# First attention rebuilt: row maxima two units ahead, one visit a unit for the V product, sums and transposes, copies on ScalarE, additions on GpSimd

## The chip, the cores and the metric

The kernel runs on 1 core of a Trainium2 chip. The metric is the device time of one execution in microseconds (us): the median of 3 runs was 1559.59 us (1556.98 to 1560.7). Beside these runs one execution was profiled; its rows are the ones shown here.

## The reference

Two cross attentions and an MLP, all in float32. Only the first attention is touched by the change. Its core is:

```python
h = jnp.concatenate([x, latents], axis=1)
q = (latents @ q_w + q_b).reshape(b, k_len, NH, DH)
kv = (h @ kv_w + kv_b).reshape(b, p + k_len, NH, DH, 2)
kmat, v = (kv[..., 0], kv[..., 1])
attn = jnp.einsum('bkhd,bnhd->bhkn', q, kmat) / DH
full_mask = jnp.concatenate([attention_mask.astype(bool), jnp.ones((b, k_len), bool)], axis=-1)
attn = jnp.where(full_mask[:, None, None, :], attn, -jnp.inf)
attn = jax.nn.softmax(attn.astype(jnp.float32), axis=-1).astype(q.dtype)
attn_out = jnp.einsum('bhkn,bnhd->bkhd', attn, v).reshape(b, k_len, H)
attn_out = attn_out @ out_w + out_b + residual
```

There are 8 batches, 256 latent rows, 512 keys (256 of the context and the 256 latents), 16 heads of 32. An MLP with an RMS norm and a second attention with 16 heads of 16 follow.

## The kernel before, in words

`program` runs `attention0`, `mlp` and `attention1` one after the other, with a barrier between them. `attention0` works in 32 **units** (8 batches of 4): a unit is 4 heads, 128 columns of the projections. All engines walk the same list of stages, which `step` writes out by hand, and wait on semaphores. The stages of unit u, with the line of TensorE (PE) in the profile:

- **K**, **Q**, **V**, **OUT** (L34 to L36): projections in three products of split operands (high and low parts), 12 matmuls each. ScalarE (ACT, L394) takes the high part of K or Q out of PSUM into `srcA`, VectorE (DVE, L440) the low part. V goes out by a copy on DVE (L445).
- **STACK**: the SP queue issues twelve DMAs (L234) that lay high and low parts one above the other in `QKS`, in one of four slots.
- **S** (L306, two matmuls a head): scores with queries on partitions, only for their row maxima, which DVE reduces (L449).
- **M** (L317): the maxima of the unit's 4 heads are transposed, negated (L455, DVE) and sent by DMA as one more row of `QKS`.
- **ST** (L333, four matmuls a head in two PSUM banks): scores with keys on partitions, the maximum already subtracted. ACT takes the exponential into `PT` (L405).
- **AV** (L353) and the sums (L357): V product and row sums, after the halves of `PT` were added up twice on DVE and GpSimd (POOL) by `add_up` (L245), two heads each. All of it goes to one PSUM bank, `OBANK`.
- **N**: reciprocal (L463) and product (L465) on DVE, then the high part (L410, ACT) and the low part (L468, DVE) of the output.
- **HT**, **HL**: the next batch's rows are loaded by SP (L544) and split (L386 on ACT, L434 on DVE), in the first unit of a batch.

In step u, PE works on ST(u), on AV(u-1) in three visits (after ST 0, ST 1 and ST 3), on S of unit u+1 from head 1 on and head 0 of unit u+2, and on Q and K of unit u+3. PSUM banks 3 to 6 (`GEN`) go round among all of S, Q, K, V, OUT and M.

## Time and profile before

| | us |
|---|---|
| median of 3 runs | 1559.59 |
| the profiled execution, its own time | 1556.16 |
| its span, first to last instruction | 1554.3 |
| first attention, start to end | 0 to 631.86 |

PE is busy 87% of the span, DVE 59%, ACT 42%, POOL 38%. PE's busy time is made of records whose ends are modelled and overlap by some 0.16 us; how long a group of matmuls holds PE is the time from its start to the start of the next group. PEclk is the granted clock: 1.0 is 2.4 GHz and 0.5 is 1.2 GHz.

### The profile page before, as it was taken

How to read it: one execution, taken by the hardware profiler on the slowest of the kernel's cores; microseconds unless marked ns; L12 is line 12 of the kernel's file. 1: busy time of each engine (PE TensorE's matmuls, PEld its weight loads, DVE VectorE, ACT ScalarE, POOL GpSimd, SP SyncE). 2: the span in 40 equal slices, each digit the busy share in tenths (PEclk: the TensorE clock that was granted, in tenths of full speed). 3: DMA queues.
4: the chain of work that ended last, by engine and by line, in shares of the span. 5: the costliest groups of instructions: out<-in, count | busy, mean ns of one | idle time of the engine just before them, and what ended most of it. 6: DMA issues, size and time to landing. Idle time of an engine off the chain costs nothing. (4 is left out here: it accounts for less than half of the span.)

```text
span 1554.3 us, 20676 instructions
## 1 busy us (share of the span) xinstructions
PE 1351.0 (87%) x7712; PEld 889.0 (57%) x7712; DVE 913.1 (59%) x1144; ACT 649.5 (42%) x1174; POOL 583.4 (38%) x576
## 2 busy tenths in 40 slices
PE   5898989989898974399999999956999998999983
PEld 3676766667676752287888888842444443444331
DVE  5487878787787866313232321146777766777750
ACT  3233334333333322244333322213776766677771
POOL 3143434333443424254100101043467646657533
PEclk9899999999999977599999999976999999999996
DMA  5433433343333320430202001027464565554421
GB/s 188 106 91 89 113 97 89 103 112 94 99 96 90 90 62 14 155 135 28 82 1 82 0 4 51 0 86 130 68 130 112 95 128 111 88 136 84 105 64 56
DMA packets 71475, 134.58 MB, mean 87 GB/s; under 512 B 17944, under 2 KB 23456, under 8 KB 71376
## 3 DMA queue, kind: packets, MB, share of 16 engines
q1 hardware_dynamic: 62864, 123.15, 32.4%
q0 software_dynamic: 8224, 9.52, 2.2%
q8 instruction: 62, 1.02, 0.3%
q10 hardware_dynamic: 288, 0.59, 0.1%
q14 instruction: 37, 0.30, 0.1%
HBM read 56.65 MB, written 13.21 MB: 45 GB/s over the span
## 5 line engine op out<-in xcount | busy, mean ns | idle before, releaser
L1298 DVE TENSOR_REDUCE a_mx<-ps 128x2 f32<-128x1024 f32 x256 | 308.7, 1222 | 108.8 <-PE ps L1196 108.8
L1260 ACT ACTIVATE a_PT<-ps 128x512 f32<-128x512 f32 x512 | 272.5, 595 | 106.5 <-PE ps L1216 106.2
L245 POOL TENSOR_TENSOR a_PT<-a_PT 128x256 f32<-128x256 f32 (+1 forms) x128 | 148.8, 1191 | 294.0 <-PE ps L353 294.0
L1216 PE MATMUL ps<-a_QKS 49*128 49x512 f32 x512 | 197.7, 462 | 21.1 <-DMA a_QKS<-a_mrow 12.4
L1196 PE MATMUL ps<-a_QKS 48*128 48x512 f32 x512 | 197.9, 480 | 16.4 <-DMA a_QKS<-a_srcM 12.1
L842 DVE TENSOR_TENSOR m_g_lo<-m_g,m_g_hi 128x512 fp32r<-128x512 f32 x64 | 46.8, 731 | 265.5 <-ACT m_g_hi L788 265.0
L1216 PEld LDWEIGHTS ps<-a_QKS 49*128 49x128 f32 x512 | 82.7, 189 | 181.2 <-ACT a_PT L1260 120.5
L449 DVE TENSOR_REDUCE a_mx<-ps 128x1 f32<-128x512 f32 x256 | 163.3, 679 | 31.6 <-PE ps L306 31.2
L405 ACT ACTIVATE a_PT<-ps 128x512 f32<-128x512 f32 x256 | 137.7, 593 | 75.9 <-PE ps L333 74.2
L1226 PE MATMUL ps<-a_PT,a_V 128*32 128x512 f32 x1024 | 138.9, 615 | 0.2 <-ACT a_PT L1260 0.2
L784 ACT ACTIVATE m_g<-ps,m_b_col 128x512 f32<-128x512 f32 x64 | 44.1, 689 | 222.8 <-PE ps L36 222.7
L245 DVE TENSOR_TENSOR a_PT<-a_PT 128x256 f32<-128x256 f32 (+1 forms) x128 | 117.6, 977 | 6.5 <-PE ps L353 6.5
L394 ACT ACTIVATE a_srcA<-ps,a_bias 128x256 fp32r<-128x256 f32 x64 | 37.0, 582 | 176.4 <-PE ps L36 89.9
L333 PE MATMUL ps<-a_QKS 98*128 98x256 f32 x512 | 86.4, 292 | 21.0 <-DMA a_QKS<-a_mrow 18.4
L34 PE MATMUL ps<-m_nT_hi,m_W_hi 128*128 128x512 f32 x256 | 101.0, 395 | 2.5 <-DVE m_nT_lo L836 1.6
L34 PE MATMUL ps<-a_hT_hi,a_W_hi 128*128 128x256 f32 (+1 forms) x256 | 87.9, 343 | 17.4 <-DVE a_hT_lo L434 17.2
L34 PE MATMUL ps<-m_W_hi,m_g_hi 128*128 128x512 f32 x256 | 100.5, 392 | 2.4 <-DVE m_g_lo L842 2.4
L35 PE MATMUL ps<-m_nT_lo,m_W_hi 128*128 128x512 f32 x256 | 100.4, 392 | 0.0
L36 PE MATMUL ps<-m_nT_hi,m_W_lo 128*128 128x512 f32 x256 | 100.4, 392 | 0.0
L36 PE MATMUL ps<-m_W_hi,m_g_lo 128*128 128x512 f32 x256 | 99.7, 389 | 0.0
L35 PE MATMUL ps<-m_W_lo,m_g_hi 128*128 128x512 f32 x256 | 99.6, 389 | 0.0
L333 PEld LDWEIGHTS ps<-a_QKS 98*128 98x128 f32 x512 | 78.6, 196 | 35.1 <-DMA a_QKS<-a_mrow 23.4
(139 smaller groups left out, 2614.0 us busy)
## 6 DMA issues: line engine op xcount, KB each, us to landing
a_QKS<-a_srcM SPq DMA_DIRECT2D x128, 128.0 KB, 5.1
a_QKS<-a_srcA SPq DMA_DIRECT2D x126, 96.0 KB, 2.1
a_QKS<-a_srcB SPq DMA_DIRECT2D x126, 96.0 KB, 2.2
a_QKS<-a_srcC SPq DMA_DIRECT2D x126, 96.0 KB, 2.2
a_stage<-hT SPq DMA_DIRECT2D x32, 256.0 KB, 3.0
...
a_recips<-recips_rows POOLq DMA_DIRECT2D x32, 256.0 KB, 3.8
```

The lines of the kernel that those rows point to most:

```text
L34: pe.matmul(out, w_hi, m_hi, start=first, stop=False)
L35: pe.matmul(out, w_hi, m_lo, start=False, stop=False)
L36: return pe.matmul(out, w_lo, m_hi, start=False, stop=last)
L245: eng.tensor_tensor(PT[:, head, 0:n], PT[:, head, 0:n], PT[:, head, n:2 * n], ALU.add).then_inc(step_sem, 1)
L333: mm = pe.matmul(psum[:, p % ST_BANKS, k * LAT:(k + 1) * LAT], QKS[0:98, slot, x, LAT + kt * P:LAT + (kt + 1) * P], QKS[0:98, slot, x, 0:L ...
L405: act.activation(PT[:, h % PT_HEADS, half * BANK:(half + 1) * BANK], psum[:, p % ST_BANKS, :], ACT.Exp, scale=SCALE).then_inc(exp_done, 1)
L449: dve.tensor_reduce(mx[:, q, x:x + 1], psum[:, GEN[(n + q) % len(GEN)], :], AX_X, ALU.max).then_inc(gen_released, 1)
L1196: mm = pe.matmul(psum[:, bank + x % 2, :], QKS[rows, slot, pair, q * P:(q + 1) * P], QKS[rows, slot, pair, L:2 * L], start=True, stop=True)
L1216: pe.matmul(psum[:, bank, :], QKS[rows, slot, pair, L + kt * P:L + (kt + 1) * P], QKS[rows, slot, pair, 0:L], start=True, stop=True).then_ ...
L1226: mm = pe.matmul(psum[j * ROWS:(j + 1) * ROWS, OBANK, :], V[:, b % 2, 2 * x + g // 2, g % 2, j, :], PT[:, x, j, :], start=(x == 0), stop=( ...
L1260: act.activation(PT[:, kt, 2 * a + pair, :], psum[:, c.piece % ST_BANKS, :], ACT.Exp, scale=SCALE).then_inc(ring_done, 1)
L1298: dve.tensor_reduce(mx[:, v % 2, q, pair:pair + 3:2], psum[:, bank:bank + 2, :], AX_X, ALU.max).then_inc(gen_released, 1)
```

## The change

One list `WALK` replaces the turns. In step u PE begins with AV(u-1) in one visit, then SUM(u-2), then M(u+1); then for each head j come ST(u, j), S(u+2, j) and one projection (`fill`): K(u+3), Q(u+3), and V or OUT. All four S of a unit are now two units ahead. S has two banks of its own (3 and 4), and each S waits until the one before is reduced (`s_released`); K, Q, V and OUT alternate in banks 5 and 6; M shares the three banks of ST. DVE reduces a head's maxima in one instruction of 1024 columns instead of two of 512. ACT copies V, negates M and copies `OBANK` out to `raw` (**OC**), so that N works in SBUF. All additions go to POOL, whose casts and mask DMAs go away: the stack is now six DMAs a unit on SP, with the weights' columns reordered so that 128 partitions lie in the order of the stack. N(u-2) stands behind K(u+3), and its low part (NS) behind Q(u+3). The row stage has three buffers instead of two, and all four HT of a batch stand together. At the start K comes ahead of Q, and all of S(1) stands before step 0. The last unit's sums are made on PE without additions.

```diff
-    GEN = (3, 4, 5, 6)
+    S_BANK = 3
+    X_BANKS = (5, 6)
     OBANK = 7
     PT_HEADS = 2 * HPG
...
-        PROLOGUE = [("HL", 0, 0), ("HL", 0, 1), ("HT", 0, 0), ("HL", 0, 2), ("HT", 0, 1), ("HL", 0, 3),
-                    ("HT", 0, 2), ("HT", 0, 3), ("Q", 0, 0), ("K", 0, 0), ("STACK", 0, 0),
-                    ("HL", 1, 0), ("HL", 1, 1), ("Q", 1, 0), ("K", 1, 0), ("V", 0, 0), ("V", 0, 1)]
-        PROLOGUE += [("S", 0, j) for j in range(HPG)] + [("M", 0, 0), ("STACK", 1, 0)]
-        PROLOGUE += [("Q", 2, 0), ("K", 2, 0), ("V", 0, 2), ("V", 0, 3), ("S", 1, 0), ("STACK", 2, 0)]
-
...
+        PROLOGUE = [("K", 0, 0), ("Q", 0, 0), ("STACK", 0, 0), ("K", 1, 0), ("Q", 1, 0), ("STACK", 1, 0)]
+        PROLOGUE += [("S", 0, j) for j in range(HPG)] + [("M", 0, 0), ("K", 2, 0), ("Q", 2, 0), ("STACK", 2, 0)]
+        PROLOGUE += [("V", 0, 0), ("V", 0, 1)] + [("S", 1, j) for j in range(HPG)]
+        PROLOGUE += [("HL", 1, ft) for ft in range(STAGES)]
+
+        def step(u):
+
+            g, b = u % FT, u // FT
+            project = u + 3 < UNITS
+            out = [("AV", u - 1, 0)] * (u > 0) + [("SUM", u - 2, 0)] * (u > 1)
+            out += [("OC", u, 0)] * (u > 0) + [("M", u + 1, 0)] * (u + 1 < UNITS)
+            fill = {0: [("K", u + 3, 0), ("Q", u + 3, 0), ("V", b, 2), ("V", b, 3)],
+                    1: [("K", u + 3, 0), ("Q", u + 3, 0), ("OUT", b - 1, 0), ("OUT", b - 1, 1)],
+                    2: [("K", u + 3, 0), ("Q", u + 3, 0), ("V", b + 1, 0)],
+                    3: [("K", u + 3, 0), ("Q", u + 3, 0), ("V", b + 1, 1)]}[g]
             for j in range(HPG):
...
-                out += [("ST", lu, j)]
-                if not (first and lu == 0):
-                    out += [("AV", lu - 1, x) for x in ((0,), (1,), (), (2,))[j]]
-                if j < 2 and g == 1 and not (first and b == 0):
-                    out += [("OUT", b - 1, j)]
-                if j == 3 and lu + 1 < units:
-                    out += [("M", lu + 1, 0)]
-                if j == 3 and g == 0 and more:
-                    out += [("HT", b + 1, 0), ("HT", b + 1, 1), ("HL", b + 1, 2), ("HL", b + 1, 3)]
-                u, part = lu + 1 + (j + 1) // HPG, (j + 1) % HPG
-                if u < units:
-                    out += [("S", u, part)]
-                out += [("ADD", lu - 1, 0)] * (j == 1 and not (first and lu == 0))
-                out += [("Q", lu + AHEAD, 0)] * (j == 1 and project)
-                out += [("K", lu + AHEAD, 0)] * (j == 2 and project)
-            out += [("N", lu - 1, 0)] * (not (first and lu == 0))
...
+                out += [("ST", u, j)] + [("S", u + 2, j)] * (u + 2 < UNITS)
+                for kind, v, x in fill[j:j + 1]:
+                    there = {"V": v < B, "OUT": v >= 0}.get(kind, project)
+                    out += [(kind, v, x)] * there
+                if j == 0 and u > 0:
+                    out += [("ADD", u - 1, 0), ("ADD", u - 1, 1)]
+                if j == 0 and u > 1:
+                    out += [("N", u - 2, 0)]
+                if j == 1 and u > 1:
+                    out += [("NS", u - 2, 0)]
+                if j == 1 and u > 0:
+                    out += [("ADD", u - 1, 2)]
+                if j == 1 and project:
+                    out += [("STACK", u + 3, 0)]
+                if j == 2 and u > 0:
+                    out += [("ADD", u - 1, 3)]
+            if g == 0 and b + 1 < B:
+                out += [("HT", b + 1, ft) for ft in range(FT)]
+                out += [("HL", b + 1, ft) for ft in range(STAGES, FT)]
             if g == 0:
-                out += [("HT", b + 1, 2), ("HT", b + 1, 3)] * more
...
+                if kind == "S":
+                    ends[kind, v] = c.s
+                if kind in ("Q", "K", "V"):
+                    ends[kind, v] = c.x - 1
+            return out
+
+        WALK = counted(PROLOGUE + [s for u in range(UNITS) for s in step(u)] + TAIL)
+
+        def x_bank(c):
+            return X_BANKS[c.x % 2]
+
...
+                    if kind == "V":
+                        act.wait_ge(x_filled, c.x + 1)
+                        act.activation(V[:, v % 2, x, :], psum[:, x_bank(c), :],
+                                       ACT.Copy).then_inc(x_released[c.x % 2], 1)
...
+                    if kind == "M":
+                        act.wait_ge(ring_filled, c.piece + 1)
+                        if v > 0:
+                            act.wait_ge(max_loaded, 16 * v)
+                        act.activation(mrow[:, :], psum[0:HPG, c.piece % ST_BANKS, 0:LAT], ACT.Copy,
+                                       scale=-1.0).then_inc(ring_done, 1)
...
+                    if kind == "OC":
+
+                        cols = slice(0 if v <= UNITS else LAT, 2 * LAT if v > 1 else LAT)
+                        act.wait_ge(outs_done, min(v, UNITS))
+                        if v > 1:
+                            act.wait_ge(sums_done, v - 1)
+                        if v > 2:
+                            act.wait_ge(o_lo, v - 2 if v <= UNITS else v - 3)
+                        act.activation(raw[:, v % 2, cols], psum[:, OBANK, cols], ACT.Copy).then_inc(o_copied, 1)
...
                     if kind == "S":
-                        for q in range(QT):
-                            dve.wait_ge(gen_filled, t * PER_TURN + n + q + 1)
-                            dve.tensor_reduce(mx[:, q, x:x + 1], psum[:, GEN[(n + q) % len(GEN)], :], AX_X,
-                                              ALU.max).then_inc(gen_released, 1)
...
+                        dve.wait_ge(s_filled, c.s + 1)
+                        dve.tensor_reduce(mx[:, v % 2, :, x], psum[:, S_BANK:S_BANK + QT, :], AX_X,
+                                          ALU.max).then_inc(s_released, 1)
...
+                        sums = raw[:, v % 2, LAT:2 * LAT]
+                        outs = raw[:, (v + 1) % 2, 0:LAT]
+                        dve.wait_ge(o_copied, v + 2)
+                        dve.reciprocal(sums, sums).then_inc(recip_done, 1)
+                        dve.wait_ge(recip_done, v + 1)
+                        dve.tensor_tensor(outs, outs, sums, ALU.mult).then_inc(o_scaled, 1)
+                    if kind == "NS":
+                        dve.wait_ge(o_hi, v + 1)
+                        dve.scalar_tensor_tensor(out=OT_lo[:, g, :], in0=raw[:, (v + 1) % 2, 0:LAT],
...
+                if kind == "ADD":
+                    head = (HPG * v + x) % PT_HEADS
+                    pool.wait_ge(outs_done, v + 1)
+                    pool.tensor_tensor(PT[:, head, 0:2 * LAT], PT[:, head, 0:2 * LAT],
+                                       PT[:, head, 2 * LAT:4 * LAT], ALU.add).then_inc(half_added, 1)
+                    pool.wait_ge(half_added, HPG * v + x + 1)
+                    pool.tensor_tensor(PT[:, head, 0:LAT], PT[:, head, 0:LAT], PT[:, head, LAT:2 * LAT],
+                                       ALU.add).then_inc(added, 1)
...
+                n = FT * v + ft
+                if n >= STAGES:
+                    sp.wait_ge(ht_lo, n - STAGES + 1)
...
+                        for use in end[1:]:
+                            wait_released(sp, use)
+                        if v < RING:
+                            sp.wait_ge(fixed_rows, v + 1)
+                        else:
+                            sp.wait_ge(ring_filled, end[0])
+                        for r, q_src, k_src in ((1, src_hi, src_lo), (2, src_lo, src_hi)):
+                            rows = slice(r * D, (r + 1) * D)
+                            sp.dma_start(QKS[rows, slot, :, 0:LAT].bitcast(F32),
+                                         q_src[:, 0:LAT].bitcast(F32)).then_inc(stack_loaded[slot], 16)
+                            sp.dma_start(QKS[rows, slot, :, LAT:QK].bitcast(F32),
+                                         k_src[:, LAT:QK].bitcast(F32)).then_inc(stack_loaded[slot], 16)
+                        sp.dma_start(QKS[0:D, slot, :, :].bitcast(F32),
+                                     src_hi[:, :].bitcast(F32)).then_inc(stack_loaded[slot], 16)
+                        sp.dma_start(QKS[96:97, slot, :, LAT:QK].bitcast(F32),
+                                     mask_d[v // FT]).then_inc(stack_loaded[slot], 16)
...
+    def by_dim(w):
+        return w.reshape(*w.shape[:-1], 4, 4, 32).swapaxes(-1, -2).reshape(w.shape)
```

DVE, in the step of an ordinary unit: `a_srcC` and `a_srcB` are the low parts of Q and K, the reductions are of S. Before, the chain of N stands at the step's end:

```order
L440 SCALAR_TENSOR_TENSOR a_srcC<-ps,a_bias,a_srcA 128x256 [waits a0_qk_hi]
L449 TENSOR_REDUCE a_mx<-ps 128x1 [waits a0_gen_filled] x2
L440 SCALAR_TENSOR_TENSOR a_srcB<-ps,a_bias,a_srcA 128x512 [waits a0_qk_hi]
L455 TENSOR_SCALAR a_mrow<-ps 4x256 [waits a0_max_loaded,a0_gen_filled]
L449 TENSOR_REDUCE a_mx<-ps 128x1 [waits a0_gen_filled] x2
L463 RECIPROCAL a_rsum<-ps 128x256 [waits a0_o_lo,a0_av_done]
L465 TENSOR_TENSOR a_oscaled<-ps,a_rsum 128x256 [waits a0_recip_done]
L468 SCALAR_TENSOR_TENSOR a_OT_lo<-a_oscaled,a_bias,a_OT_hi 128x256 [waits a0_o_hi]
L445 COPY a_V<-ps 128x512 [waits a0_gen_filled]
L449 TENSOR_REDUCE a_mx<-ps 128x1 [waits a0_gen_filled] x4
```

Now, `a_src_lo` with 512 columns is the low part of K, the one with 256 that of Q:

```order
L432 SCALAR_TENSOR_TENSOR a_src_lo<-ps,a_bias,a_src_hi 128x512 [waits a0_qk_hi]
L444 RECIPROCAL a_raw<-a_raw 128x256 [waits a0_o_copied]
L446 TENSOR_TENSOR a_raw<-a_raw 128x256 [waits a0_recip_done]
L438 TENSOR_REDUCE a_mx<-ps 128x2 [waits a0_s_filled]
L432 SCALAR_TENSOR_TENSOR a_src_lo<-ps,a_bias,a_src_hi 128x256 [waits a0_qk_hi]
L449 SCALAR_TENSOR_TENSOR a_OT_lo<-a_raw,a_bias,a_OT_hi 128x256 [waits a0_o_hi]
L438 TENSOR_REDUCE a_mx<-ps 128x2 [waits a0_s_filled] x3
```

Reciprocal and product moved in between the low part of K and the reduction of S(u+2, 1), and the copy of V and the additions are gone.

PE, at the beginning of a step: before, L333 is ST, L353 AV (its first and second visit's two chunks of keys), L306 S:

```order
L333 MATMUL ps<-a_QKS 128x256 [waits a0_exp_done,a0_max_loaded]
L333 MATMUL ps<-a_QKS 128x256
L333 MATMUL ps<-a_QKS 128x256 [waits a0_exp_done]
L333 MATMUL ps<-a_QKS 128x256
L353 MATMUL ps<-a_PT,a_V 32x256 [waits a0_o_scaled,a0_exp_done]
L353 MATMUL ps<-a_PT,a_V 32x256 x7
L306 MATMUL ps<-a_QKS 128x512 [waits a0_gen_released] x2
L333 MATMUL ps<-a_QKS 128x256 [waits a0_exp_done]
L333 MATMUL ps<-a_QKS 128x256
L333 MATMUL ps<-a_QKS 128x256 [waits a0_exp_done]
L333 MATMUL ps<-a_QKS 128x256
```

Now, L318 is AV, L332 the sums, L296 the transposes of M, L305 ST, L287 S. This is the second step of a batch:

```order
L318 MATMUL ps<-a_PT,a_V 32x256 [waits a0_x_released1,a0_o_copied,a0_ring_done]
L318 MATMUL ps<-a_PT,a_V 32x256 x15
L332 MATMUL ps<-a_PT,a_ones 32x256 [waits a0_added]
L332 MATMUL ps<-a_PT,a_ones 32x256 x3
L296 MATMUL ps<-a_ident,a_mx 4x128 [waits a0_ring_done,a0_s_released]
L296 MATMUL ps<-a_ident,a_mx 4x128
L305 MATMUL ps<-a_QKS 128x256 [waits a0_ring_done,a0_max_loaded]
L305 MATMUL ps<-a_QKS 128x256
L305 MATMUL ps<-a_QKS 128x256 [waits a0_ring_done]
L305 MATMUL ps<-a_QKS 128x256
L287 MATMUL ps<-a_QKS 128x512 [waits a0_s_released,a0_stack_loaded3]
L287 MATMUL ps<-a_QKS 128x512
```

AV stands once and ahead of ST, the sums and M directly behind it, and each S now waits for `s_released`; in this step AV also waits for the copy of the batch's last V (`x_released1`).

## Rows read from the trace of the kernel before

**Rows 1.** Page, part 1: busy us, share, instructions

```profile
PE 1351.0 (87%) x7712; PEld 889.0 (57%) x7712; DVE 913.1 (59%) x1144; ACT 649.5 (42%) x1174; POOL 583.4 (38%) x576
```

**Rows 2.** Stretches: length, busy PE, PEld, DVE, ACT, POOL, PEclk, DMA share, GB/s

```profile
0.00:67.81 67.81, 42.79 (x183) 32.45 (x183) 33.97 (x45) 20.59 (x27) 15.55 (x21) 0.93 0.49 143
67.81:555.45 487.64, 447.16 (x3000) 332.36 (x3000) 390.33 (x570) 172.66 (x333) 194.93 (x210) 0.96 0.37 97
555.45:631.86 76.41, 46.16 (x274) 28.48 (x274) 39.60 (x51) 14.98 (x29) 21.48 (x19) 0.73 0.13 37
```

**Rows 3.** Timeline of PE, one ordinary step: start us, duration, instruction

```profile
314.64 1.07 PE L353 MATMUL ps<-a_PT,a_V 128*32 128x256 f32 x16
315.64 0.73 PE L306 MATMUL ps<-a_QKS 97*128 97x512 f32 x2
...
318.36 0.28 PE L34 MATMUL ps<-a_hT_hi,a_W_hi 128*128 128x256 f32 x1
...
319.78 0.64 PE L333 MATMUL ps<-a_QKS 98*128 98x256 f32 x4
320.26 0.63 PE L306 MATMUL ps<-a_QKS 97*128 97x512 f32 x2
320.73 0.39 PE L34 MATMUL ps<-a_hT_hi,a_W_hi 128*128 128x512 f32 x1
...
323.50 0.64 PE L333 MATMUL ps<-a_QKS 98*128 98x256 f32 x4
324.06 0.64 PE L357 MATMUL ps<-a_PT,a_ones 128*32 128x256 f32 x8
325.26 0.38 PE L317 MATMUL ps<-a_ident,a_mx 128*4 128x128 f32 x2 [0.56 <-DVE a_mx L449]
```

**Rows 4.** Timeline of PE where a batch's first step ends

```profile
343.01 0.74 PE L333 MATMUL ps<-a_QKS 98*128 98x256 f32 x4 [1.88 <-DMA a_QKS<-a_mrow]
345.88 0.65 PE L353 MATMUL ps<-a_PT,a_V 128*32 128x256 f32 x4 [2.13 <-DVE a_oscaled L465]
```

**Rows 5.** Timeline of ACT and DVE in the step of rows 3

```profile
314.51 1.08 ACT L405 ACTIVATE a_PT<-ps 128x512 f32<-128x512 f32 x2 [1.86 <-PE ps L333]
...
323.69 0.69 ACT L394 ACTIVATE a_srcA<-ps,a_bias 128x512 fp32r<-128x512 f32 x1 [2.26 <-PE ps L36]
...
325.13 0.74 DVE L440 SCALAR_TENSOR_TENSOR a_srcB<-ps,a_bias,a_srcA 128x512 fp32r<-128x512 f32 x1
...
327.31 1.74 DVE L463 RECIPROCAL a_rsum<-ps 128x256 f32<-128x256 f32 x1
329.08 0.42 DVE L465 TENSOR_TENSOR a_oscaled<-ps,a_rsum 128x256 f32<-128x256 f32 x1
```

**Rows 6.** Groups of instructions: count, busy us, mean ns, idle before

```profile
L1298 DVE TENSOR_REDUCE a_mx<-ps 128x2 f32<-128x1024 f32 x256 | 308.7, 1222 | 108.8 <-PE ps L1196 108.8
L245 POOL TENSOR_TENSOR a_PT<-a_PT 128x256 f32<-128x256 f32 (+1 forms) x128 | 148.8, 1191 | 294.0 <-PE ps L353 294.0
L245 DVE TENSOR_TENSOR a_PT<-a_PT 128x256 f32<-128x256 f32 x64 | 44.9, 740 | 0.0
L434 DVE TENSOR_TENSOR a_hT_lo<-a_stage,a_hT_hi 128x512 fp32r<-128x512 f32 x32 | 20.6, 682 | 2.2 <-ACT a_hT_hi L386 2.0
```

**Rows 7.** DMA issues: KB each, us to landing; one issue on SP

```profile
a_QKS<-a_srcA SPq DMA_DIRECT2D x91, 96.0 KB, 2.1
a_stage<-hT SPq DMA_DIRECT2D x22, 256.0 KB, 2.9
...
344.18 0.59 SPq L234 DMA_DIRECT2D a_QKS<-a_srcC  x1
```

**Rows 8.** Stretches as in rows 2, after rows 4 and around 570 us

```profile
344.80:351.70 6.90, 5.82 (x25) 3.82 (x26) 2.67 (x5) 2.52 (x5) 0.00 (x0) 0.51 0.67 162
...
570.10:573.50 3.40, 1.32 (x13) 0.61 (x11) 3.40 (x8) 1.59 (x4) 0.00 (x0) 1.00 0.20 77
573.50:576.90 3.40, 1.56 (x5) 0.75 (x5) 2.71 (x5) 0.00 (x0) 0.00 (x0) 0.51 0.00 1
```

More of the change, by code:

```diff
@@ L71, in attention0 @@
     ST_BANKS = 3
-    GEN = (3, 4, 5, 6)
+    S_BANK = 3
+    X_BANKS = (5, 6)
     OBANK = 7
     PT_HEADS = 2 * HPG
+    STACK = 16 * 6
+    STAGES = 3
+    Q, K, V_, O_ = range(4)
     with ExitStack() as ctx:
@@ L117, in attention0 @@
         w_hi = sem("w_hi")
-        w_lo = sem("w_lo")
+        w_lo = [sem(f"w_lo{m}") for m in range(4)]
         masked = sem("masked")
@@ L184, in step @@
             if g == 0:
-                out += [("HT", b + 1, 2), ("HT", b + 1, 3)] * more
-            out += [("V", b + 1, n) for n in ((), (0,), (1, 2), (3,))[g]] * more
-            if g == 1:
-                out += [("HL", b + 2, 0), ("HL", b + 2, 1)] * (not last)
+                out += [("XB", b - 1, x) for x in range(QT)] * (b > 0)
+            if g == 1 and b + 2 < B:
+                out += [("HL", b + 2, ft) for ft in range(STAGES)]
             if g == 2:
-                out += [("XL", b, 0), ("XL", b, 1)]
@@ L191, in step @@
-            if g == 3:
-                out += [("XB", b, 0), ("XB", b, 1)]
-            return out
-        USES = {"S": QT, "Q": 1, "K": 1, "M": 1, "V": 1, "OUT": 1}
-        def counted(stages, n):
-            out = []
-            for stage in stages:
-                out.append((*stage, n))
-                n += USES.get(stage[0], 0)
-            return out, n
-        prologue, n0 = counted(PROLOGUE, 0)
-        first_turn, n1 = counted([s for lu in range(TURN) for s in step(lu, True, False)], n0)
@@ L237, in add_up @@
-        def add_up(eng, t, lv, heads, half, done):
-            first = t * (2 * TURN) + 2 * lv
-            for step_sem, before, n in ((half, None, 2 * LAT), (done, half, LAT)):
-                for k, j in enumerate(heads):
-                    head = (HPG * lv + j) % PT_HEADS
-                    if before is not None:
-                        eng.wait_ge(before, first + k + 1)
-                    eng.tensor_tensor(PT[:, head, 0:n], PT[:, head, 0:n], PT[:, head, n:2 * n],
-                                      ALU.add).then_inc(step_sem, 1)
+                out += [("XL", b, x) for x in range(QT)]
@@ L534, in _ @@
             pool.wait_ge(fixed_rows, RING)
-            walk(pool, stages)
+            for kind, v, x, c, end in WALK:
+                if kind == "ADD":
[6 more added lines that the diff above has]
+                                       ALU.add).then_inc(added, 1)
+                if kind == "XB":
+                    if v == 0 and x == 0:
+                        pool.wait_ge(bo_loaded, 16)
+                    pool.wait_ge(x_loaded[x], 16 * (v + 1))
+                    pool.tensor_tensor(xb[:, x, :], xb[:, x, :], bo[:, :], ALU.add).then_inc(bo_added, 1)
@@ L550, in stages, with load_weight @@
+            def load_weight(m, w):
+                sp.dma_start(staged(m), w.rearrange("(t p) n -> p t n", p=P)).then_inc(w_loaded[m], 16)
+            def stages(todo):
+                for kind, v, x, c, end in todo:
+                    slot = v % RING
                     if kind == "HL":
-                        load_rows(t, lv, x)
+                        load_rows(v, x)
                     if kind == "STACK":
-                        k_use = [m for k, v, _, m in todo if k == "K" and v == lv][0]
```

534 lines of the change are left out of this document (227 added, 307 removed).

## The prediction

> **What bounds the kernel now.** I read the page first: PE is busy 87% of the span, every other engine 59% or less [rows 1]. Then the stretches of the first attention, the only part that the change touches. From the start of unit 1 to that of unit 29 it takes 487.64 us, 28 units or seven batches of 69.7 us, at a mean granted clock of 0.96 [rows 2]. Then PE's timeline of a step, to price each visit from its start to the next one's start at 2.4 GHz [rows 3]: sixteen instructions of AV 1.00 (314.64 to 315.64), S 0.47, Q 1.42, K 2.77 (V and OUT have as many matmuls of 512 columns), ST 0.48 ahead of S and 0.56 ahead of a narrow visit, the sums 0.64 without the wait of 0.56 behind them. For M I take 0.2. Last the waits: once a batch, at the end of its first step, PE waits 1.88 for the row of maxima and 2.13 for the scaled output [rows 4], and then runs 6.90 us at a clock of 0.51 [rows 8]. So a batch is PE's stream, some small waits, and this one hole with a slow stretch behind it.
>
> **PE's stream after the change.** No matmul goes away. A unit has 4 x 0.48 + 4 x 0.47 + 2.77 + 1.42 + 2.0 + 0.64 + 0.2 = 10.8, and 0.1 for one change to narrow visits and back instead of three: 10.9. Four units and the six V and OUT at 2.77 make 60.2 us a batch. That is 9.5 below 69.7, and all that the change can gain in a batch: the hole is filled (the maxima are two units ahead, so neither the row nor the output is waited for), and the waits behind the sums go.
>
> **The new wait.** DVE works in order. Behind the low part of K(u+3) now stand reciprocal and product, and only then the reduction of S(u+2, 1), for which PE must wait before it may issue S(u+2, 2), since S has one pair of banks. Counted from the end of K on PE: ACT begins the high part 0.19 later (323.69 after 323.50) and takes 0.69, then DVE 0.74 for the low part, 1.74 for the reciprocal, 0.42 for the product [rows 5] and 1.22 for a reduction of 1024 columns [rows 6], together 5.0. PE meanwhile has ST, S, Q and ST: 2.85. It waits 2.15 in each unit that projects. Before, reciprocal and product stood at the end of the step, where four banks stood between S and its reduction.
>
> Now POOL adds for all four heads while the product runs in SBUF. The nearest row is the addition of 256 columns on DVE, 0.74 in the mean with POOL adding beside it [rows 6], against 0.42 for the product [rows 5]: 0.3 more; the far end is one whole addition of POOL, 1.2 [rows 6]; nothing if POOL pauses. I take 0.4, near the row, in three units of four (in the second step K is late and POOL nearly done): 1.2 a batch. With 4 x 2.15 = 8.6 that is 9.8. The Trainium skill ("SBUF — State Buffer", "Who interferes with whom") says that a DVE instruction with two SBUF inputs and a GpSimd one that reads SBUF exclude each other for a whole instruction. By that rule the product could lose the whole 1.2 in each of the three units, and a batch would be 2.4 longer.
>
> **Smaller waits.** In two steps of four nothing stands between ST 3 with its S and the next AV. Exponentials end 1.5 after ST's start (the ST that ended at 314.64 began 0.56 before, its two exponentials end at 315.59 [rows 3, 5]); PE is there after 0.95, and V's copy, now on ACT in front, adds 0.3 of its 0.6: 0.9, twice, 1.8. In the second step AV needs the copy of the V just made: 0.9. There K needs the new batch's rows. After the last V come its copy (0.8), a high part (0.55, like an exponential [rows 5]), a low part (0.68 [rows 6]), which frees one of three buffers for the fourth load, 2.9 to its landing [rows 7], then again 0.55 and 0.68: 6.2. PE reaches K after 0.9 + 2.0 + 0.6 + 0.2 + 0.1 + 0.95 = 4.8, so it waits 1.4; with 0.5 for POOL against the last low part 1.9 (bounds 1.4 and 2.5). OUT waits 0.3 for the last low part. Sum 1.8 + 0.9 + 1.9 + 0.3 = 4.9. A batch is then 60.2 + 9.8 + 4.9 = 74.9 at full clock.
>
> **The clock.** Around 570 us PE was busy 1.32 of 3.40 us at full clock, and stood at 0.51 right after [rows 8]; the hole of rows 4 did the same in each batch. The new waits of 2.15 to 2.55 are as long as either of its two parts, but they come alone, five in a batch with the one before K. Nothing in the trace shows one alone with full work on both sides, so the bounds are none and all five. I take half, 2.5. A slow stretch of 6.9 costs 3.4, less 0.4 of the small waits that it covers: 3.0. That is 7.5, and a batch is 82.4, which is 12.7 more than now; seven make +88.9.
>
> **What is hidden.** POOL's eight additions are at most 8 x 1.19 = 9.5 a unit [rows 6], from one AV until the sums a step later, some 15 us away. DVE loses 4 additions, V's copy and M, ACT gains V, M and the copy of `OBANK`; both have room. What they lose or gain costs nothing except in the chain above. The stack: six issues on SP at 0.6 move the same 12 x 96 KB. Now they begin when Q's low part is done, 5.8 after K's end; S of that unit is reached at 5.4 + 0.47 + 2.77 + 0.95 + 0.9 + 3.4 = 13.9. That leaves 8.1. A DMA of 96 KB landed 2.1 after its issue at one issue every 0.6 [rows 7], so at that rate the bytes take 12 x 0.6 + 1.5 = 8.7 at most, and less with fewer issues; I take it as just hidden, with 0 to 2 us a unit as bounds. The mask's DMA and M's row stand on the same queue and have a step's time.
> The Trainium skill ("SBUF — State Buffer", "Door 1: The DMA port swizzle") gives 189 GB/s for a DMA into 32 partitions and some 2 us fixed. By it an estimate for 1.18 MB is 8.2 us, 0.1 a unit late, 3 us in all.
>
> **Start and end.** The stretch to unit 1 is 67.81 [rows 2]. K and Q of unit 0 come about 2.5 earlier, but S(1) stands alone ahead of step 0, each head paced by 0.47 + 0.25 + 1.22 = 1.9 with PE idle in between: about 6.5 more than interleaved, one more slow stretch 3.4, and the first stack's longer way 1.5. I take +9 (bounds +2 and +13). The end is 76.41 at a clock of 0.73 [rows 2], since both engines' additions, N and the next unit wait for one another. After: step 29 17.5, AV 2, two rounds of additions on POOL 19, two visits of sums and the copies 5, two chains of N 6, OUT and its store at low clock 9: 58. I take -18 (bounds -8 and -24).
>
> **Sum.** 88.9 + 9 - 18 = +80 on the profiled execution's 1556.16: 1636. The median of the runs is 3.4 above that execution, which makes 1639; I say 1638.
>
> **Rivals.**
> - The forecast: PE waits at S(u+2, 2) in every projecting unit and about half of these waits bring the low clock. Chance 0.46, 1610 to 1665.
> - The waits are there, but the clock stays: alone they are too short. For it speaks that waits of 0.56 in every unit never brought it down, against it rows 8. A batch of 74.9 gives 7 x 5.2 + 9 - 18 = +27: 1586. Chance 0.20.
> - Every wait brings the low clock, or the stacks come late as well: 74.9 + 15 = 89.9, seven times 20.2 more, less 9: +132: 1688. Chance 0.18.
> - Faster: the wait at S(u+2, 2) isn't there or is small, because reciprocal and product have run before K's low part is due, or take less on SBUF operands. It decides below 1.5 us a unit: at that a batch is 71.2 and start and end make up for it. Against it speaks the order on DVE, where K's low part stands first, and that 1.74 is a row of the same size. With no such wait a batch is 65.1 and the whole -41: 1518. Chance 0.13, and 0.03 for no change.
>
> 0.3% of the time is about what a measurement of this kernel can tell from no change. The range 1576 to 1688 takes in the first two rivals' main part and half of the third. Faster 0.13, same 0.03, slower 0.84.
>
> **What the profile would show.** Right: between ST and S on PE a wait of 2 to 2.6 us put down to the reduction, once a unit, 27 times; a second one before K of each batch; PEclk below 0.9 in the middle stretch; POOL busy some 9 us a unit and never waited for until unit 30; no wait for the row of maxima. Wrong: if the wait at S is under 1.5, if PEclk stays at 0.96 or above, or if S of head 0 waits for the stack's DMA in each unit.

## The result and the profile after

The changed kernel takes 1676.36 us (median of 4 runs, 1669.44 to 1681.43) against 1560.14 for the kernel before: ratio 1.0745, 95% interval 1.0702 to 1.0787. It is slower by 116 us where the prediction said 80, on the forecast side and inside the range, but in the region that the prediction had given to its third rival. The profiled execution took 1675.93 us with a span of 1674.1.

The page, part 1, and below it the three stretches of the first attention that answer to [rows 2], cut again at the start of unit 1, at that of unit 29 and at the end of the attention (columns as there):

```profile
PE 1387.8 (83%) x7736; PEld 925.0 (55%) x7736; DVE 771.3 (46%) x824; ACT 692.6 (41%) x1271; POOL 630.7 (38%) x600
...
0.00:81.87 81.87, 46.51 (x189) 35.06 (x189) 34.38 (x32) 22.84 (x32) 8.80 (x9) 0.85 0.62 133
81.87:682.04 600.17, 475.86 (x2996) 365.05 (x2998) 264.91 (x289) 210.09 (x419) 243.75 (x238) 0.90 0.49 79
682.04:741.87 59.83, 44.00 (x300) 27.85 (x300) 24.27 (x23) 17.55 (x36) 26.58 (x27) 0.80 0.08 28
```

The start is 14.1 longer, the seven batches in the middle 112.5 (85.7 each where there were 69.7), the end 16.6 shorter: 110.0. The remaining 9.8 us lie behind the first attention, in code that nobody touched. DVE is busy 142 us less, as the change does, and it bought nothing.

What PE waited for, the four groups of the first attention that matter (engine, line, what was waited for: us in all, times, longest; L287 is S, L34 a K, V or OUT, L318 AV; prologue and end are in these sums):

```profile
PE ps L287 <- DVE a_mx L438: 65.6, 36, 2.7
PE ps L287 <- DMA a_QKS<-mask_rows: 44.9, 19, 7.7
PE ps L34 <- DVE a_hT_lo L420: 31.6, 8, 15.4
PE ps L318 <- ACT a_PT L375: 11.5, 16, 0.7
```

The first row is the wait that was forecast, at S of head 2. The second is the one that was forecast as "just hidden": S of head 0 waits for its stack. One step of PE shows both (start us, duration, instruction, in brackets the idle time ahead of it and what ended it):

```profile
122.55 1.93 PE L318 MATMUL ps<-a_PT,a_V 128*32 128x256 f32 x32 [0.71 <-ACT a_PT L375]
124.30 0.61 PE L332 MATMUL ps<-a_PT,a_ones 128*32 128x256 f32 x8
124.85 0.38 PE L296 MATMUL ps<-a_ident,a_mx 128*4 128x128 f32 x2
124.98 0.72 PE L305 MATMUL ps<-a_QKS 98*128 98x256 f32 x4
127.38 0.73 PE L287 MATMUL ps<-a_QKS 97*128 97x512 f32 x2 [1.68 <-DMA a_QKS<-mask_rows]
...
133.05 0.64 PE L305 MATMUL ps<-a_QKS 98*128 98x256 f32 x4
135.66 0.73 PE L287 MATMUL ps<-a_QKS 97*128 97x512 f32 x2 [1.97 <-DVE a_mx L438]
...
142.40 1.93 PE L318 MATMUL ps<-a_PT,a_V 128*32 128x256 f32 x32 [0.72 <-ACT a_PT L375]
```

And DVE between the two, the chain of which the prediction wrote, from the end of K on PE at 130.68:

```profile
131.60 0.75 DVE L432 SCALAR_TENSOR_TENSOR a_src_lo<-ps,a_bias,a_src_hi 128x512 fp32r<-128x512 f32 x1 [2.23 <-ACT a_src_hi L360]
132.27 1.74 DVE L444 RECIPROCAL a_raw<-a_raw 128x256 f32<-128x256 f32 x1
134.04 0.42 DVE L446 TENSOR_TENSOR a_raw<-a_raw 128x256 f32<-128x256 f32 x1
134.38 1.22 DVE L438 TENSOR_REDUCE a_mx<-ps 128x2 f32<-128x1024 f32 x1
```

The reduction ends at 135.60 and S starts at 135.66: 4.98 after K's end, where 5.0 was worked out. The profile counts the wait from the modelled end of ST, 0.16 later than PE could have started S (133.05 + 0.48 = 133.53); counted as the prediction counts, it is 2.13, and 2.15 was forecast. PE waits for the row of maxima nowhere in the middle stretch, and for POOL's sums nowhere in the first attention.

### The profile page after: what moved, and what is told of

Its sections match the earlier page's. It is cut to its first block and busy times, and to the rows that moved or that the text cites. A ratio compares the mean times of both kernels' runs of the same rounds, so it can differ in the third digit from the quotient of the medians.

```text
span 1674.1 us, 20129 instructions
## 1 busy us (share of the span) xinstructions
PE 1387.8 (83%) x7736; PEld 925.0 (55%) x7736; DVE 771.3 (46%) x824; ACT 692.6 (41%) x1271; POOL 630.7 (38%) x600
## 5 line engine op out<-in xcount | busy, mean ns | idle before, releaser
L1267 DVE TENSOR_REDUCE a_mx<-ps 128x2 f32<-128x1024 f32 x256 | 308.5, 1221 | 112.2 <-PE ps L1165 112.1
L491 POOL TENSOR_TENSOR a_PT<-a_PT 128x512 f32<-128x512 f32 x124 | 159.9, 1290 | 430.6 <-PE ps L318 430.6
L438 DVE TENSOR_REDUCE a_mx<-ps 128x2 f32<-128x1024 f32 x128 | 156.6, 1223 | 212.0 <-PE ps L287 210.7
L287 PE MATMUL ps<-a_QKS 97*128 97x512 f32 x256 | 93.0, 446 | 111.7 <-DVE a_mx L438 65.6
L34 PE MATMUL ps<-a_hT_hi,a_W_hi 128*128 128x512 f32 (+1 forms) x256 | 96.7, 378 | 31.8 <-DVE a_hT_lo L420 31.6
L287 PEld LDWEIGHTS ps<-a_QKS 97*128 97x128 f32 x256 | 41.7, 202 | 125.5 <-DVE a_mx L438 75.1
L360 ACT ACTIVATE a_src_hi<-ps,a_bias 128x512 fp32r<-128x512 f32 x64 | 37.1, 581 | 167.8 <-PE ps L36 159.7
L34 PE MATMUL ps<-m_nT_hi,m_W_hi 128*128 128x512 f32 x256 | 100.9, 394 | 2.5 <-DVE m_nT_lo L805 1.6
L34 PE MATMUL ps<-m_W_hi,m_g_hi 128*128 128x512 f32 x256 | 100.5, 393 | 2.4 <-DVE m_g_lo L811 2.4
L1165 PEld LDWEIGHTS ps<-a_QKS 48*128 48x128 f32 x512 | 80.9, 196 | 32.1 <-DMA a_QKS<-a_srcM 18.8
```

The lines of the kernel that those rows point to most:

```text
L34: pe.matmul(out, w_hi, m_hi, start=first, stop=False)
L287: mm = pe.matmul(psum[:, S_BANK + q, :], QKS[0:97, slot, x, q * P:(q + 1) * P], QKS[0:97, slot, x, LAT:QK], start=True, stop=True)
L438: dve.tensor_reduce(mx[:, v % 2, :, x], psum[:, S_BANK:S_BANK + QT, :], AX_X, ALU.max).then_inc(s_released, 1)
L491: pool.tensor_tensor(PT[:, head, 0:2 * LAT], PT[:, head, 0:2 * LAT], PT[:, head, 2 * LAT:4 * LAT], ALU.add).then_inc(half_added, 1)
L1165: mm = pe.matmul(psum[:, bank + x % 2, :], QKS[rows, slot, pair, q * P:(q + 1) * P], QKS[rows, slot, pair, L:2 * L], start=True, stop=True)
L1267: dve.tensor_reduce(mx[:, v % 2, q, pair:pair + 3:2], psum[:, bank:bank + 2, :], AX_X, ALU.max).then_inc(gen_released, 1)
```

## Experiments

Every change below is made to the changed kernel. "Middle" is the stretch from unit 1 to unit 29, from the start of one AV to that of the other; its waits and its low clock are read from the profiled execution, PE's gaps over 0.1 us and the time at 1.2 GHz added up. "At S head 0" counts every gap there; in six runs the first of them is put down to no DMA (0.7 to 1.9 us, in e9 10.9). "Rest" is all behind the first attention.

| run | median us | ratio to before | batch | PE waits in the middle | at S head 0 | at S head 2 | low clock | rest |
|---|---|---|---|---|---|---|---|---|
| before | 1560.1 | | 69.7 | 38 | | | 42 | 922 |
| after | 1676.4 | 1.0745 | 85.7 | 124 | 38 | 53 | 120 | 932 |
| e1 N first | 1629.0 | 1.0461 | 79.8 | 104 | 69 | 0 | 89 | 929 |
| e2 stack in two | 1618.8 | 1.0400 | 77.9 | 91 | 4 | 53 | 79 | 923 |
| e3 both | 1562.0 | 1.0030 | 70.1 | 60 | 23 | 0 | 27 | 926 |
| e4 two queues | 1634.7 | 1.0499 | 80.3 | 104 | 14 | 57 | 79 | 938 |
| e5 whole rows | 1682.1 | 1.0780 | 86.9 | 134 | 44 | 58 | 113 | 933 |
| e6 less adding | 1671.2 | one run | 84.4 | 122 | 41 | 53 | 102 | 935 |
| e7 refill | 1550.5 | 0.9934 | 68.5 | 42 | 6 | 0 | 34 | 935 |
| e8 by head | 1647.9 | 1.0563 | 81.9 | 109 | 19 | 57 | 92 | 933 |
| e9 by rows | 1995.1 | 1.2785 | 127.5 | 370 | 296 | 53 | 406 | 933 |

### e1: N ahead of the first reduction

```
             out += [("OC", u, 0)] * (u > 0) + [("M", u + 1, 0)] * (u + 1 < UNITS)
...
+            out += [("N", u - 2, 0)] * (u > 1)
             for j in range(HPG):
...
-                if j == 0 and u > 1:
-                    out += [("N", u - 2, 0)]
```

> Reciprocal and product of unit u-2 stand ahead of the first reduction of the step on DVE instead of behind the low part of K; nothing else moves. Theory (the wait at S of head 2 is DVE's order): 27 waits of 1.97 us shrink to 0.3 or less, 53 us less idle time, some 20 us less low clock with it, so 1676 becomes about 1605; the stack's waits at S of head 0 stay at 35 to 45 us. Rival (the stack sets the pace of a step and takes the time over): the waits at S of head 0 grow from 38 to about 90 us and the time stays at 1665 or more. Second rival (the reduction waits for the row or the copy instead): the wait moves to S of head 1, 1 us or more a unit.

Ratio 1.0461 (1.0423 to 1.0498): 47 us faster than the changed kernel, where the theory said 70. The wait at S of head 2 is gone from the middle, so its cause was DVE's order. But both theory and rival were half right: S of head 0 now waits in every unit, 29 times, 76.0 us with the prologue. Waits on PE in its chain:

```profile
PE ps L286 <- DMA a_QKS<-mask_rows: 76.0, 29, 7.6
```

The stack took over 30 of the 53 us. The product, now beside POOL's additions, takes 0.667 in the mean of 27 (0.444 in the changed kernel); PE does not wait for it there:

```profile
L445 DVE TENSOR_TENSOR a_raw<-a_raw 128x256 f32<-128x256 f32 x27 | 18.0, 667 | 0.9
```

### e2: the stack in two parts

```
+                if j == 0 and project:
+                    out += [("KSTACK", u + 3, 0)]
...
+                    if kind == "KSTACK":
+                        wait_released(sp, end[1])
...
+                        for r, k_src in ((0, src_hi), (1, src_lo), (2, src_hi)):
+                            sp.dma_start(QKS[r * D:(r + 1) * D, slot, :, LAT:QK].bitcast(F32),
+                                         k_src[:, LAT:QK].bitcast(F32)).then_inc(stack_loaded[slot], 16)
```

> The K part of a stack (three DMAs of 256 KB and the mask) is issued when K's low part is done, the Q part (three of 128 KB) where the whole stack stood; seven DMAs instead of six, same bytes; the rest as in the changed kernel. Theory (the stack is late because it starts late, the bytes take some 9 us at about 130 GB/s): it begins about 3.5 us earlier, the waits at S of head 0 fall from 38 to under 8 us, low clock by some 15 us, so 1676 becomes 1625 to 1635; the 27 waits at S of head 2 stay at 1.97. Rival (it is late because of what each DMA into 32 partitions costs and their number): one DMA more makes it no earlier, time 1665 to 1680.

Ratio 1.0400 (1.0343 to 1.0457), 57.6 us faster, more than the 41 to 51 expected. In the middle one wait of 3.8 us for a stack is left, after the prologue; the waits at S of head 2 stay at 1.97:

```profile
80.90:626.40 545.50, 454.48 (x2996) 351.60 (x2997) 266.77 (x289) 210.10 (x419) 249.30 (x238) 0.93 0.55 87
```

against 600.17 before the edit: 33 us less waiting, and 41 us less low clock, which is worth half, 20. So the stack's term is the one of the sum that failed.

### e3: both

```
+            out += [("N", u - 2, 0)] * (u > 1)
...
+                    out += [("KSTACK", u + 3, 0)]
...
```

> Both edits: N ahead of the first reduction, and the stack in two parts. Theory: the sum of the two, 90 us less idle time and 40 us less low clock (at half speed, worth 20): 1560 to 1575, that is, within 1% of the kernel before. Rival (each hides the other's wait, and the stack's rate is now the bound, about 11 us from K's low part to its last landing against a step of 15): waits at S of head 0 of 1 us or more a unit remain, time 1590 or more.

1562.04, ratio 1.0030 (1.0007 to 1.0054): the loss of 7.5% is gone, as the theory said, and nothing is gained. The two edits give 47.4 and 57.6 alone and 114.3 together. The rival is right in a small way: 23 us of waiting for stacks remain, in 15 units.

### e4: the largest DMA on ACT's queue

```
-                        sp.dma_start(QKS[0:D, slot, :, :].bitcast(F32),
-                                     src_hi[:, :].bitcast(F32)).then_inc(stack_loaded[slot], 16)
...
+                    if kind == "STACK":
+                        act.wait_ge(qk_hi, 2 * v + 2)
...
+                        act.dma_start(QKS[0:D, v % RING, :, :].bitcast(F32),
+                                      src_hi[:, :].bitcast(F32)).then_inc(stack_loaded[v % RING], 16)
```

> As the changed kernel, but the stack's largest DMA (384 KB, the high parts) is issued by ACT on its own queue right behind Q's high part, beside SP's five. Theory (bytes into 32 partitions at a time set the rate, not the queue): the last landing comes at most 1 us earlier, waits at S of head 0 stay at 25 us or more, time 1660 to 1678. Rival (SP's queue sets it: issues at 0.6 us and one after the other): the last landing comes 3 us earlier, these waits nearly vanish, time 1625 to 1640.

1634.66, ratio 1.0499 (1.0447 to 1.0550). By its numbers this is the rival's result, and still not its mechanism. ACT can issue 1.46 us before SP, since it needs not wait for DVE's low part, and I had left that out. Where S waits for the stack, it comes free 10.9 to 11.3 us after the first issue, as in the changed kernel (11.1 to 11.2 in most units): a second queue made the stack start earlier and not move faster.

### e5: whole rows

```
-                        for r, q_src, k_src in ((1, src_hi, src_lo), (2, src_lo, src_hi)):
...
+                        for r, src in ((1, src_lo), (2, src_lo), (0, src_hi)):
+                            sp.dma_start(QKS[r * D:(r + 1) * D, slot, :, :].bitcast(F32),
+                                         src[:, :].bitcast(F32)).then_inc(stack_loaded[slot], 16)
```

> As the changed kernel, but the stack moves in three DMAs of 384 KB whose packets are whole rows of 3 KB, instead of five with packets of 3, 2 and 1 KB; the same bytes. For that its second and third block hold the low parts of both K and Q, which leaves the products of high and low parts out and squares the low ones; its time is what counts. In the changed kernel S waits in 18 of 28 units, each time until 11.1 to 11.2 us after the stack's first issue, with the DMA engines over 90% busy. Theory (packets set it: 640 a stack before, 384 now): the last landing comes 2 us or more earlier, the waits at S of head 0 fall from 38 to under 10 us, time 1625 to 1645. Rival (bytes into 32 partitions set it): again 10.5 to 11.2 us from first issue to S, waits above 25 us, time 1660 to 1680.

1682.13, ratio 1.0780 (1.0748 to 1.0813). The theory of the packets falls: with 384 packets instead of 640 the stack is no faster, 11.7 to 11.9 us in most units. SP issues all of it in 2.7 us (from 314.82), and PE waits until 326.74, 11.9 later:

```profile
314.82 1.26 SPq L527 DMA_DIRECT2D a_QKS<-a_src_lo  x2
316.12 0.61 SPq L527 DMA_DIRECT2D a_QKS<-a_src_hi  x1
316.77 0.77 SPq L529 DMA_DIRECT2D a_QKS<-mask_rows  x1
...
326.74 0.72 PE L287 MATMUL ps<-a_QKS 97*128 97x512 f32 x2 [2.39 <-DMA a_QKS<-mask_rows]
```

### e8 and e9: the same bytes in twelve DMAs

e8:

```
+                        for j in range(HPG):
+                            for r, src in ((1, src_lo), (2, src_lo), (0, src_hi)):
+                                sp.dma_start(QKS[r * D:(r + 1) * D, slot, j, :].bitcast(F32),
+                                             src[j:P:HPG, :].bitcast(F32)).then_inc(stack_loaded[slot], 16)
```

e9, in its place:

```
+                                sp.dma_start(QKS[r * D + 8 * j:r * D + 8 * (j + 1), slot, :, :].bitcast(F32),
+                                             src[D * j:D * (j + 1), :].bitcast(F32)).then_inc(stack_loaded[slot], 16)
```

> As the run with whole rows (three blocks of 3 KB rows, low parts in two of them, which leaves the products of high and low parts out), but each block goes head by head, as in the kernel before: 12 DMAs of 96 KB, each from every fourth partition of the source into 32 partitions. There a stack landed 9.7 us after its first issue, with the DMA engines some 60% busy; the run with three DMAs took 11.7 to 11.8. Theory (the small form moves the same bytes faster, its length is 12 issues at 0.63 and 2.1 for the last): S comes free 9.7 to 10.2 us after the first issue, the waits at S of head 0 fall from 44 to under 15 us, time 1635 to 1655. Rival (here the bytes into 32 partitions take their time in any form): 11.2 us or more, time 1665 to 1685.

> As the run head by head, but each of the 12 DMAs of 96 KB takes 32 neighbouring partitions of the source into 8 partitions of the stack, all four heads of them. Theory (a DMA is the slower the fewer partitions it writes at a time): a DMA takes longer than one issue, S comes free 12 us or more after the first issue, waits at S of head 0 of 50 us or more, time 1680 or more. Rival (only size and number of the DMAs count): the same as head by head, 9.7 to 10.2 us.

e8: 1647.87, ratio 1.0563 (1.0537 to 1.0589), 34 us faster than e5 with the same bytes and nine DMAs more. In the shortest cases S comes free 9.6 to 9.7 us after the first issue, 2.7 after the last of the twelve. Six cases lie above 10: in four SP itself was held up between issues, in two the last landing is later (3.3 and 3.5 after the last of the twelve). S also waits for the mask's DMA, which is issued behind the stack in all these forms (in e8 0.64 later) and which the prediction left out of the stack's way. e9: 1995.12, ratio 1.2785 (1.2749 to 1.2821), 20 to 21.5 us a stack. Some of SP's issues, of e8:

```profile
304.18 1.23 SPq L528 DMA_DIRECT2D a_QKS<-a_src_lo  x2
305.45 0.59 SPq L528 DMA_DIRECT2D a_QKS<-a_src_hi  x1
```

and of e9, with the wait that follows them on PE:

```profile
322.23 1.45 SPq L528 DMA_DIRECT2D a_QKS<-a_src_lo  x2
323.73 0.67 SPq L528 DMA_DIRECT2D a_QKS<-a_src_hi  x1
...
342.60 1.22 PE L287 MATMUL ps<-a_QKS 97*128 97x512 f32 x2 [12.41 <-DMA a_QKS<-mask_rows]
```

What the DMAs did in these windows, one stack for each kernel, from its first issue (up to 1 us ahead of it in the kernel before and in e9). First the kernel before (the share of busy DMA engines in 40 slices of a window of 11.0 us, in tenths, the packets, and on q1 the time that they took as a share of 16 engines), then e8 (9.7 us, of a stack that took 10.7, since SP was held up after its first issue), e5 (11.8 us) and e9 (21.1 us):

```profile
DMA  0000000095674919267591920059392775939200
...
DMA packets 585, 1.20 MB, mean 109 GB/s; under 512 B 196, under 2 KB 200, under 8 KB 584
...
q1 hardware_dynamic: 584, 1.18, 45.0%
```

```profile
DMA  0030170100028064091360731804608228064091
...
DMA packets 577, 1.20 MB, mean 123 GB/s; under 512 B 192, under 2 KB 192, under 8 KB 576
...
q1 hardware_dynamic: 576, 1.18, 32.1%
```

```profile
DMA  0000999997999798969969997989799696000100
...
DMA packets 449, 1.21 MB, mean 102 GB/s; under 512 B 56, under 2 KB 60, under 8 KB 448
...
q1 hardware_dynamic: 448, 1.19, 77.8%
```

```profile
DMA  0001353643645545563743745546536436452000
...
DMA packets 496, 1.19 MB, mean 57 GB/s; under 512 B 104, under 2 KB 108, under 8 KB 496
...
q1 hardware_dynamic: 496, 1.19, 42.5%
```

Head by head, before and in e8, the engines are idle between issues: the twelve issues at 0.63 set the length, not the data. In e5 the engines are busy nearly throughout, and yet take longer for the same 1.18 MB. The stack's packets are of 3 KB in all four.

The shares say where the time goes. Taken over 16 engines, the packets hold them for some 50 us in e8 (32.1% of 9.7 x 16), for 147 in e5 (77.8% of 11.8 x 16) and for 143 in e9 (42.5% of 21.1 x 16). So in both slow forms a packet takes about three times as long as in e8. e5 bears it with all 16 engines at work; in e9 about half of them work at a time (the digits stand near 5), and it takes nearly twice as long as e5.

What differs in the addresses is where packets that follow one another go. Head by head a DMA writes one row to each of 32 partitions. The large DMA runs partition by partition, four rows (the heads) into one before the next. In e9 each DMA has only 8 partitions to write, four rows into each, and 96 KB take some 1.7 us (21 us for twelve) instead of hiding behind an issue of 0.6. It reads from 32 neighbouring partitions, as the kernel before did, so the reading side isn't it. But e9 changes two things at once, the partitions that a DMA writes and the engines at work, and e5 against e8 changes both the size of a DMA and the order of its rows.

The Trainium skill ("SBUF — State Buffer", "Door 1: The DMA port swizzle") says that four neighbouring partitions share one of 16 ports, of 435 GB/s in all. By it a DMA of e9 reaches 2 ports, and an estimate for 1.18 MB at 54 GB/s is 21.7 us; the trace agrees, with 20 to 21.5. By the same rule the large DMA's 32 partitions reach 8 ports, as many as in e8, so the number of ports in the whole DMA is not what makes it slow. Whether its size or the order of its rows does, the runs do not show: a large DMA in the order of the heads was not tried.

### e6: less adding on POOL

```
-                    pool.tensor_tensor(PT[:, head, 0:2 * LAT], PT[:, head, 0:2 * LAT],
-                                       PT[:, head, 2 * LAT:4 * LAT], ALU.add).then_inc(half_added, 1)
+                    pool.tensor_tensor(PT[:, head, 0:2], PT[:, head, 0:2],
+                                       PT[:, head, 2:4], ALU.add).then_inc(half_added, 1)
...
-                    pool.tensor_tensor(PT[:, head, 0:LAT], PT[:, head, 0:LAT], PT[:, head, LAT:2 * LAT],
+                    pool.tensor_tensor(PT[:, head, 0:LAT], PT[:, head, 2 * LAT:3 * LAT],
+                                       PT[:, head, 3 * LAT:4 * LAT],
```

> As the changed kernel, but POOL's wide additions (512 columns of two SBUF operands, 1.29 us each) are cut to 2 columns and the narrow ones add the last two key tiles alone, which leaves half of the keys out of the sums. POOL is busy some 3.3 us a unit instead of 8.2. Theory (the additions hardly touch DVE; the product took 0.47 against 0.425 before): the product falls to 0.43, the low part of the rows from 0.84 to about 0.70, the wait at K in a batch's second step from 2.3 to about 1.8, and the wait at S of head 2 stays within 0.1 of 1.97; time 1665 to 1680. Rival (the additions hold DVE back): the wait at S of head 2 falls to 1.6 or less, time under 1660.

One run, 1671.16, so its time alone tells little. The waits at S of head 2 stay at 1.97, and the wait at K in a batch's second step falls from 2.31 to 1.68 in the mean. First the groups of the changed kernel in the middle, then those of this run (count, busy us, mean ns, idle before):

```profile
L420 DVE TENSOR_TENSOR a_hT_lo<-a_stage,a_hT_hi 128x512 fp32r<-128x512 f32 x28 | 23.0, 861 | 35.8 <-ACT a_hT_hi L347 35.8
...
L446 DVE TENSOR_TENSOR a_raw<-a_raw 128x256 f32<-128x256 f32 x27 | 12.0, 444 | 0.9
```

```profile
L420 DVE TENSOR_TENSOR a_hT_lo<-a_stage,a_hT_hi 128x512 fp32r<-128x512 f32 x28 | 19.7, 746 | 36.1 <-ACT a_hT_hi L347 36.1
...
L446 DVE TENSOR_TENSOR a_raw<-a_raw 128x256 f32<-128x256 f32 x27 | 11.5, 425 | 0.9
```

So POOL's additions cost the product 0.02 in the mean where it stands in the changed kernel, not 0.4: 25 of the 27 take 0.42 to 0.43, most of them with no addition beside them. In e1 the product is 0.24 longer in the mean: in three units of four it runs beside an addition and takes 0.72 to 0.76, which is the 0.3 more that was read off the row of DVE's own addition.

### e7: the fill spread anew

On top of e3:

```
-            fill = {0: [("K", u + 3, 0), ("Q", u + 3, 0), ("V", b, 2), ("V", b, 3)],
+            fill = {0: [("K", u + 3, 0), ("Q", u + 3, 0), ("V", b, 3)],
...
-                    2: [("K", u + 3, 0), ("Q", u + 3, 0), ("V", b + 1, 0)],
-                    3: [("K", u + 3, 0), ("Q", u + 3, 0), ("V", b + 1, 1)]}[g]
+                    2: [("K", u + 3, 0), ("Q", u + 3, 0), (None, 0, 0), ("V", b + 1, 0)],
+                    3: [("K", u + 3, 0), ("Q", u + 3, 0), ("V", b + 1, 1), ("V", b + 1, 2)]}[g]
...
```

> N first and the stack in two parts, and the fill spread anew: V 3 of a batch in its first step at head 2 with the next batch's rows turned in behind it one head earlier, V 0 of the next batch at head 3 of the third step, V 1 and V 2 at heads 2 and 3 of the fourth; in the prologue V 2 stands between the heads of S(1). Theory: against the kernel with both edits the wait for V's copy (7 x 0.78) and two of three waits for exponentials (about 7 x 0.72) go, the wait at K falls from 2.45 to about 1.6, the start is 1 to 3 us shorter, and low clock falls a little: 20 us less, about 1542, 1.1% under the kernel before. Rival (the shorter first and third steps reach S before the stack is in): waits at S of head 0 grow from 23 to over 40 us and the time stays within 1555 to 1570.

1550.54 (8 runs), ratio 0.9934 (0.9909 to 0.9959): 0.66% below the kernel before, small but clear of the interval. The gain over e3 is 11.5 us where 20 were expected. The three stretches:

```profile
0.00:82.30 82.30, 46.99 (x192) 35.63 (x192) 34.54 (x34) 23.69 (x34) 8.80 (x9) 0.88 0.63 132
82.30:561.70 479.40, 437.38 (x2996) 334.70 (x2996) 273.05 (x288) 206.44 (x417) 246.20 (x238) 0.96 0.63 98
561.70:619.30 57.60, 41.61 (x300) 27.02 (x300) 24.21 (x24) 17.57 (x36) 26.46 (x26) 0.85 0.14 35
```

The copy of V is no longer waited for and the stacks hardly (6 us), but AV waits 1.75 for the exponentials once a batch, with the high parts of the new rows now ahead of them on ACT, K still 1.75 in the mean, and S of head 3 0.9. The start did not get shorter. In the profiled execution most of the gain is hidden by the rest, 935 us this time.

## Why the prediction came out as it did

**Direction and mechanism.** The wait at S(u+2, 2) was found where the prediction put it, in each of 27 units, at 1.97 (2.13 as the prediction counts) for 2.15 to 2.55, put down to the reduction, and e1 shows its cause. The stream of a batch fits as well: 85.7 less 17.7 of waits less half of 17.1 at low clock leaves 59.5, forecast 60.2. Two small errors cancel in that: AV in one visit takes 1.75 for 2.0 (122.55 to 124.30) and the sums 0.55 for 0.64, while each wait counted from start to start is 0.16 longer. The middle's granted clock is 0.90 where "below 0.9" was set.

**The step that failed: "I take it as just hidden".** The stack was sized at 8.7 us at most from its first issue, against 8.1 of room. It takes 11.1 to 11.2 in most units in which S waits (11.8 and 11.9 in two), and 18 of 28 wait, 37 us, 5.3 a batch, inside the bounds of 0 to 2 us a unit but not where the sum stood. The prediction had named this wait in each unit as a sign of being wrong, and even its own 8.7 was 0.6 more than the room. The rate came from [rows 7], one DMA of 96 KB landing 2.1 after its issue at an issue each 0.6. That row tells what a small DMA does behind SP's issues, not what a large one of the other order does; e8 gets 9.6 with small ones and e5 11.7 with large ones. For the small form too it was low: the kernel before's own stacks landed 9.0 to 11.0 after their first issue in the middle stretch, without the mask's DMA that S now waits for. And "less with fewer issues" had the sign wrong. The estimate of 8.2 us from the Trainium skill ("SBUF — State Buffer", "Door 1: The DMA port swizzle") fell short likewise. (Its 2 us stand in the section "The DMA setup-cost knee", and they were added to a rate that the page measured on whole transfers of 1 MiB, which already holds them; without them the estimate would be 6.2.) e2 prices this step: with the stack early the kernel is 57.6 us faster, 33 by waits and the rest mostly clock. Without the late stacks the changed kernel would have been about 1619 us, 19 under the prediction and still slower than before.

**The waits term.** The 0.4 for POOL against the product was 0.02 (e6), so the term of 9.8 comes to 7.7 by the profile's gaps, and to 8.5 as the prediction counts. By the rule of the Trainium skill that the prediction weighed ("SBUF — State Buffer", "Who interferes with whom") the product could have lost 1.2 in three units of four; most waits at S of head 2 are 1.93 to 1.98, so here the two hardly meet. The smaller waits came to 4.5 for 4.9: K 2.31 for 1.9, AV twice 0.72 for 0.9, V's copy 0.78 for 0.9, OUT none for 0.3.

**The clock term.** 7.5 a batch was forecast, as two and a half stretches of 6.9. Measured is 17.1 us of low clock a batch, worth up to 8.5. The sum fits and its make-up does not: the middle has 32 stretches, 29 of them 3.4 long and 3 of 6.8 (before: 5 of 6 were 6.8). So waits of 2 us alone can bring the clock down, but for a shorter stretch than the hole of [rows 4]. In e2, 23 waits over 1.4 us have no other wait in the 6 us ahead of them, and 15 are followed by such a stretch. The rival "alone they are too short" falls by that, and with it 1586. One of them in e2, with the stretch at full clock and full work ahead of it and the one at low clock behind it (columns as in [rows 2]):

```profile
267.97 0.73 PE L291 MATMUL ps<-a_QKS 97*128 97x512 f32 x2 [1.98 <-DVE a_mx L442]
...
259.20:266.00 6.80, 6.80 (x42) 5.93 (x40) 3.32 (x3) 3.91 (x8) 6.56 (x7) 1.00 0.35 121
269.44:272.86 3.42, 3.42 (x9) 2.65 (x8) 0.52 (x1) 0.00 (x0) 0.00 (x0) 0.50 1.08 126
```

**Start and end.** The end is 16.6 shorter for 18. The start is 14.1 longer for 9: the first stack alone holds S(0) back by 7.7, for which 1.5 was set, the same mistake.

**What the number owes to what.** A batch is 3.3 longer than forecast: 5.3 of stack and 1.0 of clock, less 3.0 by which waits and stream were set too high. Start, end and the rest add 5.1, 1.4 and 9.8. That the time still fell into the range is owed to its upper end, which was set for the third rival: "the stacks come late as well" is the half of it that came true, and not every wait brought the low clock. (Its 1688 also leaves out the 3.4 between profiled execution and median that the other sums add.)

**The rest.** 9.8 us lie in the untouched part, for which nothing was set. Over the eleven profiled executions with the same code there it takes 922 to 938 us (the MLP 386 to 387 in all of them, so the difference lies in the second attention), and those of the changed and the experimental kernels have no order by what was edited. Between the medians, which average this, the difference is 116. Why the low clock there comes to 80 us of the second attention in one execution and 115 in another stays open.

**Where the promise went.** Filling the hole and dropping the waits behind the sums was to give 9.5 us a batch. e3 stands at 70.1 a batch with both new waits taken away: 2.5 are given back by K's wait for the new rows, 2.2 by AV's for exponentials and V's copy, 3.3 by the stack, 1.9 by the clock, and the gain is gone. e7 takes part of that back.
